# First attention: the row of maxima of three key tiles laid into their banks by ScalarE instead of added by TensorE

## The chip, the cores and the metric

The kernel runs on one core of one Trainium2 chip. The core has five engines that run their own instruction streams and meet in semaphores: TensorE (PE; PEld is its load of weights), VectorE (DVE), ScalarE (ACT), GpSimd (POOL) and SyncE (SP), which here only issues transfers. SBUF is the working memory, PSUM holds what TensorE accumulates, in eight banks of 512 fp32 columns by 128 partitions. The metric is the device time of one launch in microseconds (us).

## What is computed

Four layers with residual connections over x of shape (2, 1024, 256): a cross attention with 16 heads of 64, a mixture of experts, a second attention, and a quantised feed-forward. The change is in the first attention only:

```python
def _L0_xattn_ref(x, latents, mask, g1, b1, g2, b2, Wq, Wkv, Wout):
    # latents = layernorm(x of the model): 1024 queries; x = ctx_1024: 77 keys
    xn = layer_norm(x, g1, b1)
    ln_lat = layer_norm(latents, g2, b2)
    q = ln_lat @ Wq
    kv = jnp.concatenate([xn, ln_lat], axis=1) @ Wkv        # 77 + 1024 keys
    k, v = jnp.split(kv, 2, axis=-1)
    weight = jnp.einsum('bhld,bhnd->bhln', q * scale, k * scale)
    weight = jnp.where(full_mask[:, None, None, :], weight, neg)
    weight = jax.nn.softmax(weight.astype(jnp.float32), axis=-1)
    out = jnp.einsum('bhln,bhnd->bhld', weight, v)
    return out.reshape(b, l, heads * dim_head) @ Wout
```

## The kernel before

`attention_phase` runs eight pairs of heads (a hardware loop), and in each pair four units (`UNITS`, j = 0 to 3, written out): two batches of two blocks of 512 queries. Units with j = 1 and 3 are called odd here, those with j = 0 and 2 even; an even unit also projects three pieces of keys (jobs `k`) for the next batch or pair. A unit works on nine key tiles (`NKT`): eight of 128 keys and a last one (tile 8) with the 77 context keys.

Scores are made with keys on partitions and 512 queries in columns, both heads of the pair at once in the two banks of one `sc` buffer; there are two such buffers, `(j * NKT + t) % 2`. To be as exact as fp32, a score is a sum of matmuls in a reduced format: high by high, high by low, low by high. A fourth term, ones by `qm`, adds the negative maximum of each query, so that ScalarE's exponential needs no bias that differs by column. Each term is one matmul for each head, on the upper or lower 64 rows, and the two go together. ScalarE takes `sc` to `probs` (six slots), GpSimd adds the nine `probs` of a unit up in `acc` (the softmax's denominators), and TensorE multiplies them with the values (job `v`) into `po`.

The maxima of unit u + 1 are found during unit u: sixteen `max` jobs (a matmul of 128 queries by 512 keys into one of three side banks, and a reduction of 512 columns by VectorE), two short ones for the context keys (`cmax`), the negated maximum of all (`negmax`), and its transpose (`turn`), which VectorE copies to `maxrow`, 8 partitions by 128: partition 4h + t holds queries 128t to 128t + 127 of head h. SP then moves these rows by two transfers into one partition each of `qm` (`row_of_maxima`), and counts them in `row_in`, for which TensorE waits ahead of the unit's first scores. `sum`, `inv` and `out` finish the unit before: the column sums of `acc`, their transpose for the reciprocals, and the product with `Wout`.

`unit_order(j)` writes out the order of these jobs; every engine takes from it what is its own. TensorE waits ahead of tile t's scores until the exponential of tile t - 2 has left their buffer (`exp_done`), and ahead of a side job until its bank is free (`side_done`); of a pair of `max` jobs it waits for both banks.

Of the kernel before, what the change touches and what calls it, by code (L numbers as in the profile page):

```python
# [57 lines left out]
def f32(ap):  # L58

    return ap.bitcast(F32)  # L60
# [376 lines left out]

SIDE = ("max", "cmax", "q", "k", "turn", "sum", "inv", "out")  # L440
PAIRED = ("max", "cmax", "out")


def unit_order(j):
    m = [("max", i) for i in range(16)]
    s, v = [("s", t) for t in range(NKT)], [("v", t) for t in range(NKT)]
    k = [[("k", i)] if j % 2 == 0 else [] for i in range(3)]
    out = [("out", i) for i in range(4)]
    first = [s[0], *m[0:2], s[1], *m[2:4], s[2], *m[4:6], *k[0], s[3], *m[6:8], s[4], *m[8:10], ("sum", 0), *v[0:4]]
    second = [("inv", 0), s[5], *m[10:12], s[6], *m[12:14], *k[1], s[7], *m[14:16], *v[4:7]]  # L450
    third = [("cmax", 0), ("cmax", 1), s[8], ("turn", 0), *out[0:2], *k[2], ("q", (j + 2) % UNITS), *out[2:4], *v[7:9]]
    return first + second + third


def attention_phase(nc, wraw, wrest, par_in, wout, mask, mask_cols, yh, yl, ctx_h, ctx_l, v_dram, x, ident):
# [24 lines left out]
    with ExitStack() as stack:  # L480
# [17 lines left out]
        o_sum = al.sb("o_sum", [P, 2 * P])  # L498
        ones = al.sb("ones", [P, QUARTER])
        onesr = al.sb("onesr", [P, P], F32R)  # L500
        mx = al.sb("mx", [P, 8, 3])
        negmax = al.sb("negmax", [P, 8])
        maxrow = al.sb("maxrow", [8, P], F32R)
# [20 lines left out]
        high_done = al.sem("high_done")  # L524
        negmax_done = al.sem("negmax_done")
        row_in = al.sem("row_in")
        sc_ready = al.sem("sc_ready")
        exp_done = al.sem("exp_done")
        pv_done = al.sem("pv_done")
# [9 lines left out]
        @block.sync  # L539
        def _(sp):  # L540
            sp.dma_start(keep_u[:, :, :], mask.unsqueeze(0).to_broadcast([P, B, C])).then_inc(mask_in, 16)
            sp.dma_start(mcol_u[0:C, :], mask_cols).then_inc(mask_in, 16)

            def load_values(b, pair):
                rows = v_dram[b * (NKT - 1):(b + 1) * (NKT - 1), :, ds(pair * P, P)]
                sp.dma_start(v[b][:, 0:NKT - 1, :], rows.rearrange("t p n -> p t n")).then_inc(v_in[b], 16)
                sp.dma_start(v[b][0:C, NKT - 1, :], v_dram[NT + b, 0:C, ds(pair * P, P)]).then_inc(v_in[b], 16)

            def row_of_maxima(n, slot):

                sp.wait_ge(side_done, n + 1)
                for h in range(2):
                    sp.dma_start(f32(qm[slot][h * DH:h * DH + 1, :]).rearrange("o (t p) -> o t p", p=P),
                                 f32(maxrow[4 * h:4 * h + 4, :])).then_inc(row_in, 16)

            load_values(0, 0)
            load_values(1, 0)
            sp.dma_start(wo[:, :, :], wout.rearrange("(n p) d -> p n d", p=P)).then_inc(wo_in, 16)
            sp.wait_ge(qm_zero, 2)
            row_of_maxima(PRO - 2, 0)  # L560

            def pair(p, last):
                n = 0
                for j in range(UNITS):
                    for kind, i in plan[j]:
                        if kind == "turn":
                            row_of_maxima(p * JOBS + (PRO + n), (j + 1) % 2)
                        n += 1
                    if j % 2 and not last:

                        sp.wait_ge(pv_done, (p * UNITS + j + 1) * NKT + PSLOTS)
                        load_values(j // 2, p + 1)

            with sp.Fori(0, PAIRS - 1) as p:
                pair(p, False)
            pair(PAIRS - 1, True)
            sp.wait_ge(row_in, (PAIRS * UNITS + 1) * 32)

# [32 lines left out]
        def _(act):  # L611
# [28 lines left out]
            with act.Fori(0, PAIRS) as p:  # L640
                for j in range(UNITS):
# [3 lines left out]
                    def exponentials(t):  # L645
# [8 lines left out]
                        if t < NKT - 1:  # L654
                            nc.scalar.activation(dst, src, ACT.Exp).then_inc(exp_done, 1)  # L655
                        else:
                            nc.scalar.activation(dst, src, ACT.Exp, bias=mcol[0:C, j // 2:j // 2 + 1]).then_inc(exp_done, 1)  # L657

                    for kind, i in orders[j]:
                        if kind == "s":  # L660
# [116 lines left out]
        def _(pe):  # L777
# [56 lines left out]
            def scores(j, t):  # L834
                rows = P if t < NKT - 1 else CP - 1
                dst = sc[(j * NKT + t) % 2]
                k_h, k_l, q_h, q_l, q_m = kh[j // 2], kl[j // 2], qh[j % 2], ql[j % 2], qm[j % 2]
                keys = slice(t * P, t * P + rows)
                terms = ((k_h, keys, q_h), (k_h, keys, q_l), (k_l, keys, q_h), (onesr, slice(0, rows), q_m))
                for m, (kk, cols, qq) in enumerate(terms):  # L840
                    for h in range(2):
                        last = pe.matmul(dst[0:rows, h, :], kk[rows_of[h], cols], qq[rows_of[h], :],  # L842
                                         start=(m == 0), stop=(m == 3))
                last.then_inc(sc_ready, 1)

            def values(j, t):
# [21 lines left out]
            with pe.Fori(0, PAIRS) as p:  # L868
                n = 0
                for j in range(UNITS):  # L870
                    u = p * UNITS + j

                    def scores_of(t):
                        g = u * NKT + t

                        pe.wait_ge(exp_done, g + 1)
                        scores(j, t)


# [1471 lines left out]
```

## Time and profile before

| | |
|---|---|
| three runs, median (lowest to highest) | 1554.08 us (1552.02 to 1554.7) |
| the profiled execution, its own time | 1564.55 us |
| its span in the profile | 1562.8 us |
| units of the first attention | 32, from about 109 to 1020 us |
| busy over the span: TensorE, VectorE, ScalarE, GpSimd | 1339.6, 974.6, 676.9, 710.0 us |
| scores with `qm` (line 842) | 576 matmuls |

Busy time of TensorE is modelled for pipelined matmuls, so a matmul's listed length overlaps the next one's; the distance of two starts is what one costs. An instruction's idle time ahead of it stands in brackets with what ended it.

### The profile page before, as it was taken

The numbers are of one execution on the slowest core, as the hardware profiler recorded it, in microseconds if no ns is written. First come the engines' busy times: TensorE is split into PE (matmuls) and PEld (weight loads), VectorE is DVE, ScalarE is ACT, GpSimd is POOL, SyncE is SP. The second block draws the span as 40 slices with busy tenths as digits, with TensorE's granted clock in tenths as the row PEclk, the third lists the DMA queues.
The fourth block names the chain that finished last, engine by engine and source line by source line (L and its number), as shares of the span: only waits on it lengthen the run. The fifth ranks groups of instructions, "written<-read, shape, count | busy, mean of one in ns | idle before, by whom it ended". The sixth has DMA issues, their size and how long they took to land. (4 is left out here: it accounts for less than half of the span.)

```text
span 1562.8 us, 24542 instructions
## 1 busy us (share of the span) xinstructions
PE 1339.6 (86%) x8338; PEld 830.5 (53%) x8349; DVE 974.6 (62%) x1751; ACT 676.9 (43%) x897; POOL 710.0 (45%) x323
## 2 busy tenths in 40 slices
PE   6969999999999999999999999979996767579208
PEld 4745555555555555555555555547665555468108
DVE  5265565556656656555656556563886598565984
ACT  5224343444443444343444344335554433347753
POOL 3416667577576675666675676632001322100000
PEclk9979999999999999999999999989997788889659
DMA  5420000000000000000000000032002000000001
GB/s 200 177 58 1 16 15 0 15 15 0 15 15 0 15 15 15 0 16 6 11 15 15 0 15 0 0 107 75 1 1 94 1 1 1 1 1 0 0 1 55
DMA packets 38122, 38.49 MB, mean 25 GB/s; under 512 B 2606, under 2 KB 34714, under 8 KB 38068
## 3 DMA queue, kind: packets, MB, share of 16 engines
q1 hardware_dynamic: 38068, 37.75, 7.3%
q8 instruction: 36, 0.59, 0.2%
q14 instruction: 18, 0.15, 0.0%
HBM read 26.49 MB, written 11.12 MB: 24 GB/s over the span
## 5 line engine op out<-in xcount | busy, mean ns | idle before, releaser
L607 POOL TENSOR_TENSOR att_acc<-att_acc,att_probs 128x1024 f32<-128x1024 f32 (+1 forms) x224 | 531.2, 2371 | 86.9 <-ACT att_probs L655 46.7
L711 DVE TENSOR_REDUCE att_mx<-att_side 128x1 f32<-128x512 f32 x528 | 339.0, 686 | 88.2 <-PE att_side L801 87.1
L655 ACT ACTIVATE att_probs<-att_sc 128x1024 f32<-128x1024 f32 x256 | 261.8, 1025 | 227.9 <-PE att_sc L842 219.6
L850 PE MATMUL att_po<-att_probs,att_v 128*64 128x512 f32 (+1 forms) x1152 | 268.5, 601 | 0.0
L602 POOL TENSOR_TENSOR att_acc<-att_probs 128x1024 f32<-128x1024 f32 x32 | 76.6, 2394 | 245.1 <-ACT att_probs L655 245.1
L850 PEld LDWEIGHTS att_po<-att_probs,att_v 128*64 128x64 f32 (+1 forms) x1152 | 74.2, 136 | 143.1 <-issue 133.2
L737 DVE SCALAR_TENSOR_TENSOR res_x<-att_side,att_o_inv,res_x 128x256 f32<-128x256 f32 x264 | 115.6, 479 | 35.6 <-PE att_side L830 25.3
L842 PE MATMUL att_sc<-att_qh,att_kh 64*128 64x512 f32 (+1 forms) x576 | 126.5, 434 | 7.0 <-ACT att_probs L655 2.8
L801 PE MATMUL att_side<-att_kh,att_qh 64*128 64x512 f32 x528 | 123.6, 463 | 6.6 <-DVE att_mx L711 5.4
L842 PE MATMUL att_sc<-att_qm,att_onesr 64*128 64x512 f32 (+1 forms) x576 | 115.1, 392 | 0.6 <-issue 0.6
L842 PE MATMUL att_sc<-att_qh,att_kl 64*128 64x512 f32 (+1 forms) x576 | 115.5, 396 | 0.0
L842 PE MATMUL att_sc<-att_ql,att_kh 64*128 64x512 f32 (+1 forms) x576 | 114.4, 392 | 0.0
L2256 PE MATMUL ffn_pm<-ffn_wt_h,res_yh 128*128 128x256 f32 x96 | 28.1, 292 | 66.1 <-DVE res_yl L2203 66.1
L657 ACT ACTIVATE att_probs<-att_sc,att_mcol 77x1024 f32<-77x1024 f32 x32 | 35.5, 1109 | 113.0 <-PE att_sc L842 113.0
L830 PE MATMUL att_side<-att_wop,att_o_raw 64*128 64x256 f32 x528 | 80.0, 398 | 5.2 <-DVE res_x L737 3.8
L842 PEld LDWEIGHTS att_sc<-att_qh,att_kh 64*128 64x128 f32 (+1 forms) x576 | 53.6, 181 | 55.2 <-issue 47.1
L801 PEld LDWEIGHTS att_side<-att_kh,att_qh 64*128 64x128 f32 x528 | 50.2, 186 | 59.7 <-DVE att_mx L711 52.2
L1549 POOL TENSOR_TENSOR nar_pr<-nar_pr,nar_tot 128x1232 f32<-128x1232 f32 x16 | 35.9, 2247 | 88.4 <-DVE nar_tot L1710 88.4
L797 PE MATMUL att_side<-res_yh,att_wh 128*128 128x512 f32 x136 | 62.7, 461 | 14.5 <-ACT att_wl L622 9.8
L1983 POOL PARTITION_ALL_REDUCE ffn_scale<-ffn_peak x5 | 2.1, 426 | 155.4 <-DVE ffn_peak L2120 123.3
L1147 ACT ACTIVATE moe_hidden<-moe_pup 128x512 bf16<-128x512 f32 (+1 forms) x96 | 50.0, 594 | 47.0 <-PE moe_pup L1384 47.0
L731 DVE RECIPROCAL att_o_inv<-att_side 128x8 f32<-128x8 f32 x33 | 6.9, 208 | 101.4 <-PE att_side L824 101.4
(314 smaller groups left out, 2444.8 us busy)
## 6 DMA issues: line engine op xcount, KB each, us to landing
v_scratch<-val_vs SPq DMA_DIRECT2D x16, 512.0 KB
att_v<-v_scratch SPq DMA_DIRECT2D x16, 512.0 KB
moe_raw<-w_upT SPq DMA_DIRECT2D x2, 1408.0 KB
res_x<-x SPq DMA_DIRECT2D x4, 512.0 KB, 6.7
moe_raw<-w_downT SPq DMA_DIRECT2D x2, 1024.0 KB, 6.4
out<-res_x SPq DMA_DIRECT2D x4, 512.0 KB, 2.9
att_qm<-att_maxrow SPq DMA_DIRECT2D x66, 2.0 KB
wv_raw<-L_xattn_Wkv SPq DMA_DIRECT2D x1, 1024.0 KB
```

What stands on the lines that cost most here:

```text
L602: nc.gpsimd.tensor_tensor(a[:, :, :], probs[(j * NKT) % PSLOTS][:, :, :], slot[:, :, :], ALU.add).then_inc(acc_done, 2)
L607: nc.gpsimd.tensor_tensor(a[0:rows, :, :], a[0:rows, :, :], slot[0:rows, :, :], ALU.add).then_inc(acc_done, 1)
L655: nc.scalar.activation(dst, src, ACT.Exp).then_inc(exp_done, 1)
L711: nc.vector.tensor_reduce(mx[:, 4 * head + tile, half:half + 1], bank[:, :], AX.X, ALU.max).then_inc(side_done, 1)
L737: last = nc.vector.scalar_tensor_tensor(out=x[:, tile + at, :], in0=bank[:, at * D:(at + 1) * D], scalar=o_inv[:, 4 * head + local + at:4 ...
L797: last = pe.matmul(bank[:, 0:w], wt[:, k, s, :], rhs, start=(m == 0), stop=(m == 5))
L801: last = pe.matmul(bank[:, :], qh[unit % 2][rows, tile * P:(tile + 1) * P], kh[kslot][rows, half * TB:(half + 1) * TB], start=True, stop=True)
L830: last = pe.matmul(bank[:, tile * D:(tile + 1) * D], o_raw[rows, local * P:(local + 1) * P], wop[rows, :], start=(tile == 0), stop=True, s ...
L842: last = pe.matmul(dst[0:rows, h, :], kk[rows_of[h], cols], qq[rows_of[h], :], start=(m == 0), stop=(m == 3))
L850: last = pe.matmul(po[rows_of[h], :], v[j // 2][0:rows, t, rows_of[h]], pr[0:rows, h, :], start=(t == 0), stop=(t == NKT - 1), skip_group_ ...
L1147: nc.scalar.activation(hidden[n % 2][0:HR[i], i, :], pup[i][0:HR[i], :], ACT.Relu).then_inc(relu_done, 1)
L1549: nc.gpsimd.tensor_tensor(p, p, tot[n % 2][:, :].unsqueeze(2).to_broadcast([P, H1, C]), ALU.mult).then_inc(norm_done, 1)
```

## The change

The fourth term falls away for tiles 4, 5 and 8. Instead SP brings the maxima by eight more transfers to all 128 partitions of a new tile `mlaid` (two heads by 512 queries): each reads one partition of `maxrow`, 128 numbers, 128 times over. ScalarE copies `mlaid` into the `sc` buffer of tiles 4 and 5 after the exponential of tile 3, and into that of tile 8 after the exponential of tile 6. TensorE's matmuls then accumulate onto what lies there (`start=False`), and wait for these copies (`laid`). ScalarE waits once a unit for all eight transfers (`mlaid_in`). The order of a unit changes too: scores in groups of four, four and one tiles (before: five, three and one), with values of three tiles behind the first group and of four behind the second (before: four and three).

```diff
@@ -437,6 +437,9 @@
 
 
 
+
+LAY_AFTER = {3: (4, 5), 6: (8,)}
+LAID = tuple(t for after in LAY_AFTER.values() for t in after)
 SIDE = ("max", "cmax", "q", "k", "turn", "sum", "inv", "out")
 PAIRED = ("max", "cmax", "out")
 
@@ -446,8 +449,8 @@
     s, v = [("s", t) for t in range(NKT)], [("v", t) for t in range(NKT)]
     k = [[("k", i)] if j % 2 == 0 else [] for i in range(3)]
     out = [("out", i) for i in range(4)]
-    first = [s[0], *m[0:2], s[1], *m[2:4], s[2], *m[4:6], *k[0], s[3], *m[6:8], s[4], *m[8:10], ("sum", 0), *v[0:4]]
-    second = [("inv", 0), s[5], *m[10:12], s[6], *m[12:14], *k[1], s[7], *m[14:16], *v[4:7]]
+    first = [s[0], *m[0:2], s[1], *m[2:4], s[2], *m[4:6], *k[0], s[3], *m[6:8], ("sum", 0), *v[0:3]]
+    second = [("inv", 0), s[4], *m[8:10], s[5], *m[10:12], *k[1], s[6], *m[12:14], s[7], *m[14:16], *v[3:7]]
     third = [("cmax", 0), ("cmax", 1), s[8], ("turn", 0), *out[0:2], *k[2], ("q", (j + 2) % UNITS), *out[2:4], *v[7:9]]
     return first + second + third
 
@@ -498,6 +501,7 @@
         o_sum = al.sb("o_sum", [P, 2 * P])
         ones = al.sb("ones", [P, QUARTER])
         onesr = al.sb("onesr", [P, P], F32R)
+        mlaid = al.sb("mlaid", [P, 2, TB])
         mx = al.sb("mx", [P, 8, 3])
         negmax = al.sb("negmax", [P, 8])
         maxrow = al.sb("maxrow", [8, P], F32R)
@@ -524,6 +528,8 @@
         high_done = al.sem("high_done")
         negmax_done = al.sem("negmax_done")
         row_in = al.sem("row_in")
+        mlaid_in = [al.sem(f"mlaid_in{h}") for h in range(2)]
+        laid = al.sem("laid")
         sc_ready = al.sem("sc_ready")
         exp_done = al.sem("exp_done")
         pv_done = al.sem("pv_done")
@@ -546,25 +552,34 @@
                 sp.dma_start(v[b][:, 0:NKT - 1, :], rows.rearrange("t p n -> p t n")).then_inc(v_in[b], 16)
                 sp.dma_start(v[b][0:C, NKT - 1, :], v_dram[NT + b, 0:C, ds(pair * P, P)]).then_inc(v_in[b], 16)
 
-            def row_of_maxima(n, slot):
+            def row_of_maxima(n, slot, last):
 
                 sp.wait_ge(side_done, n + 1)
                 for h in range(2):
                     sp.dma_start(f32(qm[slot][h * DH:h * DH + 1, :]).rearrange("o (t p) -> o t p", p=P),
                                  f32(maxrow[4 * h:4 * h + 4, :])).then_inc(row_in, 16)
+                if last:
+                    return
+
+
+                for h in range(2):
+                    for t in range(4):
+                        sp.dma_start(mlaid[:, h, t * P:(t + 1) * P],
+                                     f32(maxrow[4 * h + t:4 * h + t + 1, :]).unsqueeze(1).to_broadcast([1, P, P])
+                                     ).then_inc(mlaid_in[h], 16)
 
             load_values(0, 0)
             load_values(1, 0)
             sp.dma_start(wo[:, :, :], wout.rearrange("(n p) d -> p n d", p=P)).then_inc(wo_in, 16)
             sp.wait_ge(qm_zero, 2)
-            row_of_maxima(PRO - 2, 0)
+            row_of_maxima(PRO - 2, 0, False)
 
             def pair(p, last):
                 n = 0
                 for j in range(UNITS):
                     for kind, i in plan[j]:
                         if kind == "turn":
-                            row_of_maxima(p * JOBS + (PRO + n), (j + 1) % 2)
+                            row_of_maxima(p * JOBS + (PRO + n), (j + 1) % 2, last and j == UNITS - 1)
                         n += 1
                     if j % 2 and not last:
 
@@ -655,6 +670,16 @@
                             nc.scalar.activation(dst, src, ACT.Exp).then_inc(exp_done, 1)
                         else:
                             nc.scalar.activation(dst, src, ACT.Exp, bias=mcol[0:C, j // 2:j // 2 + 1]).then_inc(exp_done, 1)
+                        for under in LAY_AFTER.get(t, ()):
+
+                            if under == LAID[0]:
+                                for h in range(2):
+                                    act.wait_ge(mlaid_in[h], u * 64 + 64)
+                                act.wait_ge(exp_done, g + 1 + 2)
+                            elif under == LAID[-1]:
+                                act.wait_ge(exp_done, g + 1 + 2)
+                            nc.scalar.activation(sc[(j * NKT + under) % 2][:, :, :], mlaid[:, :, :],
+                                                 ACT.Copy).then_inc(laid, 1)
 
                     for kind, i in orders[j]:
                         if kind == "s":
@@ -836,11 +861,14 @@
                 dst = sc[(j * NKT + t) % 2]
                 k_h, k_l, q_h, q_l, q_m = kh[j // 2], kl[j // 2], qh[j % 2], ql[j % 2], qm[j % 2]
                 keys = slice(t * P, t * P + rows)
-                terms = ((k_h, keys, q_h), (k_h, keys, q_l), (k_l, keys, q_h), (onesr, slice(0, rows), q_m))
+                terms = [(k_h, keys, q_h), (k_h, keys, q_l), (k_l, keys, q_h)]
+                if t not in LAID:
+                    terms.append((onesr, slice(0, rows), q_m))
                 for m, (kk, cols, qq) in enumerate(terms):
                     for h in range(2):
                         last = pe.matmul(dst[0:rows, h, :], kk[rows_of[h], cols], qq[rows_of[h], :],
-                                         start=(m == 0), stop=(m == 3))
+                                         start=(m == 0 and t not in LAID), stop=(m == len(terms) - 1),
+                                         skip_group_check=(t in LAID))
                 last.then_inc(sc_ready, 1)
 
             def values(j, t):
@@ -873,7 +901,10 @@
                     def scores_of(t):
                         g = u * NKT + t
 
-                        pe.wait_ge(exp_done, g + 1)
+                        if t not in LAID:
+                            pe.wait_ge(exp_done, g + 1)
+                        else:
+                            pe.wait_ge(laid, u * len(LAID) + (LAID.index(t) + 1))
                         scores(j, t)
```

TensorE, in the second unit of the loop (j = 1): the end of the first group, from the last pair of maxima to the next maxima behind it. Lines 842 (before) and 869 (now) are scores, 801 and 826 maxima, 819 and 844 the sums of `acc`, 850 and 878 values, 824 and 849 the transpose of the sums. Before:

```order
L801 MATMUL att_side<-att_kh,att_qh 128x512 x2
L882 REGISTER_ALU
L814 REGISTER_ALU
L819 MATMUL att_side<-att_acc,att_ones 32x256 x4
L850 MATMUL att_po<-att_probs,att_v 64x512 x8
L882 REGISTER_ALU
L822 REGISTER_ALU
L824 MATMUL att_side<-res_ident,att_o_sum 128x128 x2
L842 MATMUL att_sc<-att_qh,att_kh 128x512 x2
L842 MATMUL att_sc<-att_ql,att_kh 128x512 x2
L842 MATMUL att_sc<-att_qh,att_kl 128x512 x2
L842 MATMUL att_sc<-att_qm,att_onesr 128x512 x2
```

Now:

```order
L844 MATMUL att_side<-att_acc,att_ones 32x256 x4
L878 MATMUL att_po<-att_probs,att_v 64x512 x4
L950 REGISTER_ALU
L878 MATMUL att_po<-att_probs,att_v 64x512 x2
L913 REGISTER_ALU
L847 REGISTER_ALU
L849 MATMUL att_side<-res_ident,att_o_sum 128x128 x2
L907 ISA
L869 MATMUL att_sc<-att_qh,att_kh 128x512 x2
L869 MATMUL att_sc<-att_ql,att_kh 128x512 x2
L869 MATMUL att_sc<-att_qh,att_kl 128x512 x2
L913 REGISTER_ALU
```

Values of three tiles (six matmuls) instead of four stand between the groups, the scores behind them are tile 4's instead of tile 5's, and they have three pairs.

ScalarE, the same unit, now (670 are exponentials, 681 the copies): the exponential of tile 3, then two copies, then tiles 4 to 6, then the third copy. Before, the exponentials stood there alone.

```order
L670 ACTIVATE att_probs<-att_sc 128x1024
L677 ISA
L678 REGISTER_ALU
L681 ACTIVATE att_sc<-att_mlaid 128x1024 x2
L663 REGISTER_ALU
L670 ACTIVATE att_probs<-att_sc 128x1024 x2
L663 REGISTER_ALU
L670 ACTIVATE att_probs<-att_sc 128x1024
L680 REGISTER_ALU
L681 ACTIVATE att_sc<-att_mlaid 128x1024
```

The copies stand in front of the exponentials of tiles 4 and 7 in ScalarE's order.

SP, in the second unit of a pair, now; before, the row of line 567 was not there:

```order
L559 DMA att_qm<-att_maxrow 1x4x128 x2
L567 DMA att_mlaid<-att_maxrow 128x1x128 x8
L586 ISA
L552 ISA
L552 DMA att_v<-v_scratch 128x8x128
```

The eight transfers stand behind the two rows of `qm` and ahead of the load of values for the next pair.

## Rows read from the trace of the kernel before

**Rows 1.** Table of stretches; us: start:end length, busy (instructions), clock, DMA share, GB/s
```profile
400.00:500.00 100.00, 97.67 (x627) 52.34 (x625) 59.53 (x113) 40.62 (x46) 68.67 (x30) 1.00 0.02 6
...
681.00:688.00 7.00, 6.36 (x30) 4.17 (x27) 3.10 (x5) 2.97 (x3) 1.89 (x1) 0.53 0.08 22
```

**Rows 2.** Groups of instructions by line and shape, 120 to 1000 us
```profile
L711 DVE TENSOR_REDUCE att_mx<-att_side 128x1 f32<-128x512 f32 x486 | 312.0, 686 | 82.1 <-PE att_side L801 81.0
L655 ACT ACTIVATE att_probs<-att_sc 128x1024 f32<-128x1024 f32 x244 | 249.5, 1025 | 219.2 <-PE att_sc L842 211.2
```

**Rows 3.** TensorE in order of time, odd unit: start us, length us, instruction
```profile
424.13 0.50 PE L842 MATMUL att_sc<-att_qh,att_kh 64*128 64x512 f32 x2
...
425.17 0.39 PE L801 MATMUL att_side<-att_kh,att_qh 64*128 64x512 f32 x2
425.40 0.40 PE L842 MATMUL att_sc<-att_qh,att_kh 64*128 64x512 f32 x2
...
428.92 0.50 PE L801 MATMUL att_side<-att_kh,att_qh 64*128 64x512 f32 x2
...
430.87 0.64 PE L819 MATMUL att_side<-att_acc,att_ones 128*32 128x256 f32 x8 [0.17 <-DVE att_mx L711]
...
435.39 0.50 PE L842 MATMUL att_sc<-att_qh,att_kh 64*128 64x512 f32 x2
...
439.32 2.79 PE L850 MATMUL att_po<-att_probs,att_v 128*64 128x512 f32 x12
442.04 0.65 PE L806 MATMUL att_side<-att_kh,att_qh 64*128 64x78 f32 x8
...
443.86 0.27 PE L811 MATMUL att_side<-res_ident,att_negmax 128*8 128x128 f32 x1 [0.20 <-DVE att_negmax L719]
...
450.20 0.50 PE L842 MATMUL att_sc<-att_qh,att_kh 64*128 64x512 f32 x2
```

**Rows 4.** VectorE in order of time, the same unit
```profile
425.60 6.43 DVE L711 TENSOR_REDUCE att_mx<-att_side 128x1 f32<-128x512 f32 x10 [1.01 <-PE att_side L801]
...
444.26 0.28 DVE L725 CAST att_maxrow<-att_side 8x128 fp32r<-8x128 f32 x1 [0.46 <-PE att_side L811]
```

**Rows 5.** TensorE in order of time, the even unit behind it
```profile
457.38 0.39 PE L801 MATMUL att_side<-att_kh,att_qh 64*128 64x512 f32 x2
...
459.23 0.64 PE L819 MATMUL att_side<-att_acc,att_ones 128*32 128x256 f32 x8 [0.18 <-DVE att_mx L711]
...
463.75 0.50 PE L842 MATMUL att_sc<-att_qh,att_kh 64*128 64x512 f32 x2
...
466.56 0.50 PE L797 MATMUL att_side<-res_yh,att_wh 128*128 128x512 f32 x1
...
468.15 0.50 PE L842 MATMUL att_sc<-att_qh,att_kh 64*128 64x512 f32 x2
...
469.51 2.80 PE L850 MATMUL att_po<-att_probs,att_v 128*64 128x512 f32 x12
...
480.92 0.50 PE L842 MATMUL att_sc<-att_qh,att_kh 64*128 64x512 f32 x2
```

**Rows 6.** VectorE in order of time, the even unit
```profile
457.08 0.69 DVE L747 TENSOR_TENSOR att_kl<-att_side,att_kh 128x512 fp32r<-128x512 f32 x1 [0.94 <-ACT att_kh L631]
...
474.48 0.28 DVE L725 CAST att_maxrow<-att_side 8x128 fp32r<-8x128 f32 x1 [0.48 <-PE att_side L811]
```

**Rows 7.** SP in order of time, the two row transfers of the odd unit
```profile
444.57 1.21 SPq L553 DMA_DIRECT2D att_qm<-att_maxrow  x2
```

**Rows 8.** DMA, 445.7 to 445.9 us, 40 slices of 5 ns, first row transfer
```profile
GB/s 0 0 0 0 0 0 0 0 0 0 0 0 0 0 0 0 0 0 0 102 0 0 0 103 0 0 0 103 0 0 0 103 0 0 0 1 0 0 0 0
```

**Rows 9.** DMA, 450 to 456 us, loads: packets, MB, share of 16 engines
```profile
q1 hardware_dynamic: 1128, 0.56, 32.0%
```

**Rows 10.** DMA, 81 to 83.2 us, slices of 55 ns, mask broadcast first
```profile
GB/s 0 0 11 11 14 11 17 14 11 17 12 14 14 12 17 11 12 17 11 79 79 40 18 30 87 173 39 8 21 46 61 146 133 105 121 139 180 279 251 261
```

**Rows 11.** TensorE in order of time, the unit that starts at 680.36
```profile
680.36 0.51 PE L842 MATMUL att_sc<-att_qh,att_kh 64*128 64x512 f32 x2 [2.43 <-issue]
```

## What is predicted

> **What bounds the kernel now.** I read the table of stretches first [rows 1]: in a hundred microseconds from the middle of the attention loop TensorE is busy for 97.7, at the full granted clock (1.00), and VectorE, ScalarE and GpSimd for 60, 41 and 69. The 32 units of this loop stand between about 109 and 1020 us, so the unit is what counts, and TensorE's order sets it. But a busy share does not say that each TensorE instruction costs its own length. For that I read TensorE's rows in one odd unit and one even unit beside VectorE's [rows 3 to 6]. The odd unit runs from 424.13 to 450.20 (26.07 us), the even one from there to 480.92 (30.72 us). Two matmuls on the two halves of the rows go together; such a pair takes 0.23 us (425.17 to 425.40 [rows 3]). A key tile of scores is four pairs, then one pair of maxima: 5 x 0.23 = 1.16 us. From the pair of maxima at 425.17 to the one three tiles later at 428.92 there are 3.75 us, or 1.25 a tile. VectorE says why: its ten reductions follow each other without a break, 6.43 us, 0.643 each [rows 4], or 1.29 a tile. There are three side banks, and two must be free before a pair of maxima. So inside a group of tiles VectorE is the pace, and a matmul taken away there is partly paid back as a wait for a bank.
>
> **What the change takes from TensorE.** Three pairs a unit, one each of tiles 4, 5 and 8: 3 x 0.23 x 32 = 22 us if all of it came through. Place by place:
>
> Tile 8 gives nothing. The transpose of the maxima behind it waits for VectorE's last maximum: 0.20 us of idle at 443.86 with that releaser, 1.82 us after the short maxima at 442.04 [rows 3]. These 1.82 us are matmuls of the maxima, reductions and the negated maximum; scores of tile 8 lie inside them. One pair less makes the idle 0.43 us.
>
> Tiles 4 and 5, odd unit. The sum now follows the pair at 428.92. It needs the bank of the sixth reduction, 425.60 + 6 x 0.643 = 429.46 [rows 4], so it starts at about 429.54. Before, sum, four tiles of values and the turn of the sums took 435.39 - 430.87 = 4.52 us; a tile of values takes 0.91 (three from 439.32 to 442.04), so with three tiles 3.61: scores of tile 4 start at 433.15. Counted from there: its maxima at 0.81 (1.04 in a full tile, 425.17 - 424.13, less a pair), their first reduction from 1.24 (0.43 later, as 425.60 follows 425.17) to 1.93 (0.686 each [rows 2]). The second pair would be ready at 1.74 but needs that bank: 1.98. With a gap of 0.35 behind a pair that waited, tile 6 starts at 2.33, tile 7 at 3.6, values at 4.96, that is at 438.11. One more tile of values, and we are where 439.32 was, at 439.02: 0.3 us gained, not 0.46.
>
> Even unit. The sum follows 457.38 and waits for the subtraction of the keys, 457.08 + 0.69 = 457.77 [rows 6], so 457.85; before 463.75 - 459.23 = 4.52, now 3.61: tile 4 at 461.46. From there 0.81, 1.98, the key job at 2.60 (it waits for the second reduction, 1.24 + 1.29), 1.59 for it (466.56 to 468.15 [rows 5]), tile 6 at 4.19, last maxima at 6.40, values at 6.83: 468.29, with one more tile 469.20 against 469.51: 0.3 us again. Together 32 x 0.3 = 9.6 us. This is what the change is worth if its new operand is there in time.
>
> **What it adds to ScalarE.** Three copies of 1024 elements a unit. No row has ScalarE writing scores' banks; its exponential of 1024 elements, from such a bank, takes 1.03 us [rows 2]. The bounds are nothing, if it hides, and 2 x 1.03 us a unit, if neither of the first two did. After tile 3 the exponential and two copies need 3 x 1.1 from about 429.1, until 432.4; tile 4 starts at 433.15 and tile 5 a microsecond later. The cover is sum and values; I take 0 for copies whose data is there. The third copy has the four tiles of values as cover.
>
> **What it adds to the queues.** Behind each pair of row transfers SP issues eight more: 512 KB a unit, 1024 pieces of 512 bytes. ScalarE waits for all of them in front of its first copy, and exponentials 4 to 7 stand behind that copy, as does TensorE with tile 4. When do they land? VectorE's cast of the maxima ends at 444.26 + 0.28 = 444.54 [rows 4]; SP issues at 444.57, two in 1.21 us [rows 7], and the first pieces move at 445.80 [rows 8], 1.23 us after their issue. The third transfer is therefore issued 1.21 us later, and its pieces begin 2.47 us after the cast. All ten are issued in 6 us, so issue is not the limit: the pieces are. Three rows price a piece:
> - Pieces that come from different places and go to all partitions: 1128 in 32.0% of 16 engines over 6 us, 27 ns each, 16 at a time [rows 9]. By that 1024 pieces need 1.7 us.
> - The row transfers, the only ones here from SBUF to SBUF: four pieces of 512 bytes from four partitions into one, and their marks stand four slices of 5 ns apart [rows 8]: one each 20 ns, though engines are free. By that 1024 need 20.5 us.
> - The broadcast of the context mask, 154 bytes read again and again from one place in HBM: 11 to 17 GB/s in slices of 55 ns for a microsecond [rows 10], so about 12 ns a piece, with the engines nearly idle. By that 12.3 us.
>
> What is new is that every piece of a transfer is read from one partition. The first row has nothing like it; the other two have one end, or one source, in one place, and there pieces come one after another. I take the nearest, SBUF to SBUF and 512 bytes: 20 ns, 20.5 us; bounds 1.7 and 1024 x 27 ns = 27.6 us. The Trainium skill, page "SBUF — State Buffer", section "Door 1: The DMA port swizzle", says that transfer bandwidth goes by how many of 16 ports the partitions reach, and that partitions 0 to 3 are all one port, 27 GB/s. As an estimate from that page, 512 KB would need 19.3 us and the total below would be some 38 us less; the 20 ns of the row agree with it, though no run here shows a source in one partition.
>
> So all has landed 2.47 + 20.5 = 23.0 us after the cast, and tile 4 can start 24.15 after it (wake-up 0.1, copy 1.03). An even unit's cast ends at 474.48 + 0.28 = 474.76 [rows 6]; the next, odd, unit starts at 480.92 [rows 5] and wants tile 4 at + 9.02 (433.15 - 424.13): 489.94. It gets it at 498.91: TensorE stands for 9.0 us. An odd unit's cast ends at 444.54, its successor wants tile 4 at 461.46 and gets it at 468.69: 7.2 us. Over 16 of each: 259 us. What is late next is all behind tile 4; sum and values stand ahead of it. Loads of the values queue behind these pieces by some 17 us, but are wanted two units later.
>
> The clock. In this trace TensorE once stood for 2.43 us (680.36 [rows 11]) and from 681 to 688 its granted clock was 0.53 [rows 1], nearly all at the lower level, 1.2 GHz: up to 3.3 us lost. A wait of 7 to 9 us may spend part of such a stretch while nothing runs. Between 0 and 3.3 us a unit I take 1.0: 32 us.
>
> **Sum.** -9.6 + 259 + 32 = +281 us. The profiled execution took 1564.6 us (span 1562.8) and would take 1846; it is 10.5 us above the median of the three runs, 1554.1, from which I get 1835. That is the prediction.
>
> **Rivals.**
> 1. The pieces are spread as in [rows 9], or at least not slower than 12 ns: the operand is in time. Landing 2.47 + 12.3 = 14.8 after the cast, tile 4 at 15.95; even units want it 16.9 after the cast, odd ones 15.2: 0 and 0.8 us of waits. At 1.7 us none. Total 1544 (no wait) to 1557. This is the one on the other side: it decides from 11.9 ns a piece downward, where the waits of the odd units (0.6 us) cost what the change gives. For it: engines are free, and [rows 9] has 16 at once. Against it: [rows 8] and [rows 10].
> 2. The two heads' rows are read side by side (they lie in partitions 0 to 3 and 4 to 7), since the later four transfers start 2.4 us behind: 2.47 + 2.4 + 10.2 = 15.1, odd units wait 1.1, even ones 0: 1554.1 - 9.6 + 18 = 1562. Against it: transfers of one queue go in order through the same engines. A partial overlap lies between this and the forecast.
> 3. All of TensorE's 22 us is saved, for the case that reductions are no limit: 1532. The 1.29 us of reductions a tile speak against it [rows 4].
> 4. The pieces go one at a time at their full 27 ns: 7.1 us more a unit, 2060. The 20 ns in [rows 8] speak against it.
>
> **Chances.** Forecast, 17 to 23 ns a piece, about 1730 to 1900: 0.62. Between, with rival 2 and the slow end of rival 1, 1555 to 1730: 0.17, of which 0.04 is within 0.2% of before (about what a measurement of this kernel can tell from no change). In time and faster (rivals 1 and 3): 0.19. Rival 4: 0.02. Range 1555 to 1900; the forecast's own is 1730 to 1900. Faster 0.19, same 0.04, slower 0.77.
>
> **What the changed profile would show.** A wait of ScalarE for a transfer ahead of the first copy of each unit, 7 to 10 us, and one of like size of TensorE ahead of tile 4's scores: the late operand. In rival 1 ScalarE has none, and the scores of tile 4 start 9.0 us into an odd unit. DMA pieces of 512 bytes at 25 GB/s for 20 us of each unit show the pace; over 200 GB/s for 3 us refute it. The transpose behind tile 8 still 1.8 us after the short maxima: tile 8 gives nothing. Copies near 1.0 us: ScalarE's price. A granted clock below 1 behind the waits: the 32 us. I am wrong if pieces read from one partition go to many engines at once.

## The result: 254 us slower, because the operand is there only 22 us after the maxima are

The changed kernel took 1807.32 us (median of 4 runs, 1804.06 to 1813.19), the kernel before 1553.05 us beside it (4 runs, 1546.87 to 1554.7). The ratio is 1.1638, with a 95% interval of 1.1602 to 1.1674. Forecast were 1835 us and a range of the forecast's own of 1730 to 1900. Among the runs below, the fourth of spread (1754.58 us, granted clock 0.728 in the mean where its others have 0.94) is in a slower state of the chip, and stays out of its time and ratio.

The page of the changed kernel's profiled execution (span 1811.3 us). The first line gives busy time, share of the span and instructions of each engine; PEclk the granted clock in 40 slices, in tenths; q1 packets, MB and share of 16 engines; the last two are groups with busy time and mean ns of one, and behind the bar the idle time ahead of them with what ended it:
```profile
PE 1370.1 (76%) x8146; PEld 855.3 (47%) x8157; DVE 974.2 (54%) x1751; ACT 769.7 (42%) x993; POOL 709.1 (39%) x323
...
PEclk9979988999889988998899889888899988889858
...
q1 hardware_dynamic: 74932, 54.55, 27.6%
...
L869 PE MATMUL att_sc<-att_qh,att_kh 64*128 64x512 f32 (+1 forms) x576 | 146.5, 504 | 220.6 <-ACT att_sc L681 215.5
...
L681 ACT ACTIVATE att_sc<-att_mlaid 128x1024 f32<-128x1024 f32 x96 | 96.1, 1022 | 281.5 <-DMA att_mlaid<-att_maxrow 280.5
```
The last two lines hold most of the result. ScalarE stood 280.5 us for transfers of `att_mlaid`, and TensorE 215.5 us for ScalarE's copies: of 254 us, 215.5 are this one wait. Before there was no such wait.

One unit shows it. Here are ScalarE, SP and TensorE in order of time in an odd unit, with VectorE's cast that starts it all (start, length, instruction, and in brackets the idle time before it and its releaser):
```profile
506.73 0.28 DVE L750 CAST att_maxrow<-att_side 8x128 fp32r<-8x128 f32 x1 [0.46 <-PE att_side L836]
```
```profile
507.04 1.35 SPq L559 DMA_DIRECT2D att_qm<-att_maxrow  x2
508.44 13.60 SPq L567 DMA_DIRECT2D att_mlaid<-att_maxrow  x8
```
```profile
518.23 1.02 ACT L670 ACTIVATE att_probs<-att_sc 128x1024 f32<-128x1024 f32 x1 [0.25 <-PE att_sc L869]
528.82 1.97 ACT L681 ACTIVATE att_sc<-att_mlaid 128x1024 f32<-128x1024 f32 x2 [9.56 <-DMA att_mlaid<-att_maxrow]
```
```profile
513.25 0.50 PE L869 MATMUL att_sc<-att_qh,att_kh 64*128 64x512 f32 x2
...
522.01 0.44 PE L849 MATMUL att_side<-res_ident,att_o_sum 128*128 128x128 f32 x2
529.90 0.80 PE L869 MATMUL att_sc<-att_qh,att_kh 64*128 64x512 f32 x2 [7.45 <-ACT att_sc L681]
...
540.57 0.65 PE L831 MATMUL att_side<-att_kh,att_qh 64*128 64x78 f32 x8
542.38 0.27 PE L836 MATMUL att_side<-res_ident,att_negmax 128*8 128x128 f32 x1 [0.44 <-DVE att_negmax L744]
548.72 0.50 PE L869 MATMUL att_sc<-att_qh,att_kh 64*128 64x512 f32 x2
```
The cast ends at 507.01 and the copies start at 528.82, 21.8 us later. TensorE was done with what stands ahead of tile 4 at 522.45 and waited until 529.90. The unit took 35.47 us where [rows 3] show 26.07.

The transfers themselves, 507 to 527 us in 40 slices of 0.5 us: DMA busy share in tenths, then what was moved:
```profile
DMA  0000037668576676767767677666767677675646
GB/s 0 0 4 0 4 24 30 26 27 29 18 29 28 26 27 23 27 28 28 27 22 28 26 29 91 40 28 27 26 22 25 25 28 27 24 28 22 28 22 28
```
The 16 engines have packets open for six or seven tenths of the time, some ten pieces at once, and yet mostly 22 to 30 GB/s is all that moves, for some 19 us (the stream ends at about 528.4). There is one burst, 91 GB/s in one slice at 519; the experiments tell what it is.

And the clock behind the wait, in the table of stretches (start:end, length, busy of PE, PEld, DVE, ACT, POOL, granted clock, DMA share, GB/s):
```profile
522.00:524.00 2.00, 0.44 (x4) 0.20 (x2) 0.21 (x1) 0.00 (x0) 2.00 (x1) 1.00 0.71 26
524.00:526.00 2.00, 0.00 (x0) 0.00 (x0) 0.00 (x0) 0.00 (x0) 0.08 (x1) 0.84 0.67 25
526.00:528.00 2.00, 0.00 (x0) 0.00 (x0) 0.00 (x0) 0.00 (x0) 0.00 (x0) 0.50 0.45 25
530.00:535.60 5.60, 5.60 (x26) 4.34 (x28) 2.58 (x4) 3.01 (x4) 2.76 (x2) 0.50 0.00 0
535.60:540.00 4.40, 4.40 (x26) 1.82 (x24) 2.57 (x4) 2.82 (x3) 4.32 (x2) 1.00 0.00 0
```
The granted clock falls during the wait, from 1.00 to 0.50 (1.2 GHz), and stays there for 5.6 us after TensorE works again. In that stretch it starts 26 matmuls, in the 4.4 us behind it as many. The values of the second group start at 536.98:
```profile
536.98 3.65 PE L878 MATMUL att_po<-att_probs,att_v 128*64 128x512 f32 x16
```

### The profile page after: what moved, and what is told of

It is laid out like the page before. It is cut to its first block and busy times, and to the rows that moved or that the text cites. A ratio compares the mean times of both kernels' runs of the same rounds, so it can differ in the third digit from the quotient of the medians.

```text
span 1811.3 us, 24670 instructions
## 1 busy us (share of the span) xinstructions
PE 1370.1 (76%) x8146; PEld 855.3 (47%) x8157; DVE 974.2 (54%) x1751; ACT 769.7 (42%) x993; POOL 709.1 (39%) x323
## 5 line engine op out<-in xcount | busy, mean ns | idle before, releaser
L869 PE MATMUL att_sc<-att_qh,att_kh 64*128 64x512 f32 (+1 forms) x576 | 146.5, 504 | 220.6 <-ACT att_sc L681 215.5
L670 ACT ACTIVATE att_probs<-att_sc 128x1024 f32<-128x1024 f32 x256 | 261.0, 1022 | 100.5 <-PE att_sc L869 97.9
L681 ACT ACTIVATE att_sc<-att_mlaid 128x1024 f32<-128x1024 f32 x96 | 96.1, 1022 | 281.5 <-DMA att_mlaid<-att_maxrow 280.5
L869 PEld LDWEIGHTS att_sc<-att_qh,att_kh 64*128 64x128 f32 (+1 forms) x576 | 63.8, 217 | 274.2 <-ACT att_sc L681 223.1
L826 PE MATMUL att_side<-att_kh,att_qh 64*128 64x512 f32 x528 | 132.4, 497 | 6.6 <-DVE att_mx L736 5.4
L869 PE MATMUL att_sc<-att_ql,att_kh 64*128 64x512 f32 (+1 forms) x576 | 131.3, 450 | 0.0
L869 PE MATMUL att_sc<-att_qh,att_kl 64*128 64x512 f32 (+1 forms) x576 | 131.1, 450 | 0.0
L826 PEld LDWEIGHTS att_side<-att_kh,att_qh 64*128 64x128 f32 x528 | 58.4, 217 | 54.8 <-DVE att_mx L736 46.3
L739 DVE TENSOR_REDUCE att_mx<-att_side 128x4 f32<-128x312 f32 x66 | 28.8, 477 | 92.3 <-PE att_side L831 92.3
L869 PE MATMUL att_sc<-att_qm,att_onesr 64*128 64x512 f32 x384 | 77.1, 396 | 0.0
L869 PEld LDWEIGHTS att_sc<-att_qh,att_kl 64*128 64x128 f32 (+1 forms) x576 | 64.0, 217 | 17.5
```

The lines of the kernel that those rows point to most:

```text
L681: nc.scalar.activation(sc[(j * NKT + under) % 2][:, :, :], mlaid[:, :, :], ACT.Copy).then_inc(laid, 1)
L826: last = pe.matmul(bank[:, :], qh[unit % 2][rows, tile * P:(tile + 1) * P], kh[kslot][rows, half * TB:(half + 1) * TB], start=True, stop=True)
```

## The experiments

**Theory:** the pieces of a transfer whose source is one partition share one limit, however many engines hold them, and that limit depends on where the source lies. **Rivals:** the sheer volume of 512 KB in pieces of 512 bytes is the limit; or one partition is; or the transfers of a queue follow each other strictly; and on TensorE's side, that the new order or the new copies cost the time. The experiments that leave something out or change it say so. The first four kernels ran together; the kernel before took 1553.67 us beside them (median of 7). The last four ran together as well, beside 1555.3 us (median of 23).

**spread.** Changed kernel; the eight transfers take the same bytes, in the same pieces, from a constant tile that lies in all 128 partitions. The scores of tiles 4, 5 and 8 then get a wrong last term.
```
-  f32(maxrow[4 * h + t:4 * h + t + 1, :]).unsqueeze(1).to_broadcast([1, P, P])
+  f32(onesr[:, :])
```


> The eight transfers read a constant tile in all 128 partitions instead of one partition of the maxima (same bytes, pieces, issue, waits and copies; what is added to the scores of tiles 4, 5 and 8 is then the constant 1, not the negative maximum). If the place of the source sets the pace (my theory: reads of four neighbouring partitions share one way out, some 27 GB/s), the pieces go many at a time, the operand has landed 7 to 9 us after the cast of the maxima, ScalarE and TensorE wait for it no longer, and the kernel takes what the change was worth by my sum: 1544 us, 1538 to 1550. If a piece costs 19 ns wherever it is read (cost of the queue, of descriptors or of writing SBUF from SBUF), it stays at 1807 us. If issue of ten transfers is the limit, it stays within 30 us of 1807.

It took 1545.91 us (median of three runs, 1540.69 to 1546.61), ratio 0.9935 (0.9911 to 0.9959). The view of `att_mlaid` (instructions, who waited, landing; durations in ns as minimum, median, maximum), and the transfers in slices of 0.5 us from 498:
```profile
L567 SPq DMA_DIRECT2D att_mlaid<-att_onesr x256: 525/601/633, 106.9 to 985.1; - x128
L681 ACT ACTIVATE att_sc<-att_mlaid x96: 1009/1028/1030, 117.4 to 999.2; 128x1024 f32<-128x1024 f32 x96
...
DMA to landing us min/median/max: 1.8/1.9/3.7
```
```profile
GB/s 0 0 4 2 2 131 128 72 66 128 131 109 49 105 131 42 201 232 326 253 74 0 0 0 0 0 0 0 0 0 0 0 0 0 0 0 0 0 0 0
```
No engine waits for the transfers any more. Each lands 1.9 us behind its issue, and 66 to 131 GB/s is what SP's issue of 601 ns a transfer lets through (the higher figures from 506 us on are loads of the values). Volume, size of a piece, number of transfers, the queue, and ScalarE's copies are all the same as in the changed kernel: only the place that is read differs, and with it 261 us are gone. What is left is faster than before, and no TensorE wait for a copy is left, so the copies hide. The rival that all 22 us come through falls too. The short matmuls of the maxima mark the same place in each unit; here are three in a row in spread, then in the kernel before:
```profile
412.84 0.65 PE L831 MATMUL att_side<-att_kh,att_qh 64*128 64x78 f32 x8
...
439.21 0.65 PE L831 MATMUL att_side<-att_kh,att_qh 64*128 64x78 f32 x8
...
469.12 0.65 PE L831 MATMUL att_side<-att_kh,att_qh 64*128 64x78 f32 x8
```
```profile
415.44 0.65 PE L806 MATMUL att_side<-att_kh,att_qh 64*128 64x78 f32 x8
...
472.24 0.65 PE L806 MATMUL att_side<-att_kh,att_qh 64*128 64x78 f32 x8
```
Two units take 56.28 us instead of 56.80: 0.26 a unit, 8.3 us over all 32, where the three pairs of matmuls are worth 22.

spread also shows what TensorE takes at the full clock from tile 4's first scores to the values of the second group in an odd unit:
```profile
486.93 0.50 PE L869 MATMUL att_sc<-att_qh,att_kh 64*128 64x512 f32 x2
...
491.90 3.65 PE L878 MATMUL att_po<-att_probs,att_v 128*64 128x512 f32 x16
```
These are 4.97 us. In the changed kernel's unit the same stretch takes 7.08 (529.90 to 536.98), partly at 0.50: the clock costs 2.1 us there.

**in_turn.** Changed kernel; only the order of the eight transfers differs, so that sources in partitions 0 to 3 and 4 to 7 take turns.
```
-  for h in range(2):
-      for t in range(4):
+  for t in range(4):
+      for h in range(2):
```


> The same eight transfers, heads in turn: partitions 0, 4, 1, 5, 2, 6, 3, 7 instead of 0 to 7. In the trace of the changed kernel the pace is 25 to 28 GB/s all along, with one burst where the transfers go from partition 3 to partition 4, and none where they go from one partition to the next below it. Group theory (a limit for each four partitions): two groups are read side by side, 40 to 54 GB/s, all landed 12 to 15 us after the cast; 1543 to 1565 us. If the limit lies with the single partition, or with the queue, order changes nothing: 1800 to 1813 us.

It took 1542.99 us (1540.83 to 1546.05), ratio 0.9937 (0.9921 to 0.9954). Transfers in slices of 0.5 us from 497, and the row of ScalarE's waits, 150 to 1000 us (total, times, longest):
```profile
GB/s 0 0 4 4 2 33 26 27 47 79 74 38 27 49 82 50 49 34 53 66 51 45 41 41 187 212 273 288 187 104 12 0 0 0 0 0 0 0 0 0
```
```profile
ACT att_sc L681 <- DMA att_mlaid<-att_maxrow: 26.5, 15, 1.8
```
From 509 us on, loads of the values mix with it. In the unit before no load follows; here are 473 to 484.2 us in slices of 0.28:
```profile
GB/s 4 29 33 29 26 27 26 48 75 95 57 73 46 27 27 27 53 115 51 57 33 59 37 37 35 62 82 51 66 31 59 48 27 27 62 125 48 24 26 11
```
The stream is now 10.8 us long (10.6 ns a piece): stretches of about 27 GB/s take turns with stretches of 46 to 125, in which two neighbours of the queue are read at the same time. So a queue does not work off its transfers strictly one by one; it is two neighbours from the same few partitions that hinder each other. The burst of the changed kernel comes halfway through its stream, where its order passes from partition 3 to partition 4, the one pair of neighbours of that kind that it has; from 0 to 1, 1 to 2 and so on there is none. A limit of the single partition would have let those overlap as well. ScalarE still waits a little in every other unit, up to 1.8 us, but no matmul of TensorE waits for a copy: sum and values cover that. The order of two loops is worth 264 us.

**apart.** Changed kernel; the eight maxima lie four partitions apart (0, 4, 8 and so on to 28), otherwise as it is. The transpose and VectorE's cast then handle 32 rows, and the two transfers into `qm` read rows four partitions apart.
```
-  negmax = al.sb("negmax", [P, 8])
-  maxrow = al.sb("maxrow", [8, P], F32R)
+  negmax = al.sb("negmax", [P, 32])
+  maxrow = al.sb("maxrow", [32, P], F32R)
...
-  f32(maxrow[4 * h + t:4 * h + t + 1, :]).unsqueeze(1).to_broadcast([1, P, P])
+  f32(maxrow[16 * h + 4 * t:16 * h + 4 * t + 1, :]).unsqueeze(1).to_broadcast([1, P, P])
```


> The transpose of the maxima gets 32 columns, so that the eight rows come to lie four partitions apart (0, 4, ... 28); order of the transfers as in the change. Group theory: each transfer reads another group, an engine that is done with one goes on with the next, 2 to 4 groups are read at once: landed 7 to 12 us after the cast, 1540 to 1552 us, faster than the kernel before. Single partition or queue as the limit: 1800 to 1813 us. The wider transpose and cast cost under 0.05 us a unit.

It took 1547.70 us (1546.03 to 1548.43), ratio 0.9957 (0.9941 to 0.9974). Transfers in slices of 0.5 us from 496, and their landing:
```profile
GB/s 0 0 0 4 4 6 31 28 27 51 146 74 74 32 48 68 84 89 78 46 50 146 208 297 278 202 87 30 0 0 0 0 0 0 0 0 0 0 0 0
```
```profile
DMA to landing us min/median/max: 3.5/4.0/4.9
```
Each transfer alone still begins at 27 to 31 GB/s, and neighbours overlap further: landing takes 4.0 us instead of 9.4, nobody waits. Nothing but the place of eight rows has changed, with the wider transpose and cast that put them there. Why it is some 5 us slower than in_turn, though its transfers land sooner, no row that I read tells; that stays open.

**four_rows.** Changed kernel; each transfer reads partitions 0 to 3 (or 4 to 7) in turn, 32 times, instead of one partition 128 times. The rows of `mlaid` then hold maxima of the wrong tiles. It asks whether the single partition is the limit or its group.
```
-  f32(maxrow[4 * h + t:4 * h + t + 1, :]).unsqueeze(1).to_broadcast([1, P, P])
+  f32(maxrow[4 * h:4 * h + 4, :]).unsqueeze(1).to_broadcast([4, 32, P])
```


> Each of the eight transfers reads four neighbouring partitions 32 times over instead of one 128 times over (same bytes; the maxima then lie with other queries than theirs in tiles 4, 5 and 8). Group theory: the four share one way out, 25 to 28 GB/s as now, 1800 to 1815 us. If the single partition is the limit: up to four times as fast, no wait left, 1540 to 1570 us.

It took 1951.35 us (one run). Slices of 0.75 us from 516:
```profile
DMA  0001111111111111112111111111113884320000
GB/s 0 4 8 20 23 22 22 24 23 24 23 23 25 23 23 22 22 22 39 22 22 20 20 21 20 22 22 22 22 21 87 215 236 97 111 66 21 0 0 0
```
Four partitions are no faster than one: 20 to 25 GB/s. The time expected (1800 to 1815) was missed: the pace is lower than the changed kernel's, not the same. The busy row says why it isn't the same experiment: one to two tenths instead of six or seven, about three engines at a time instead of ten. I read this as the four rows of the source being dealt to four engines. A piece then takes 68 ns (median), and the 1024 of a unit take 23.2 us, one each 22.6 ns. Alone, this run would leave open that four engines can't do more. Against that stands the price of [rows 9]: at 27 ns a piece four engines would move 76 GB/s, so these wait for something that they share. That it is the four partitions, and not each one, is shown by where the changed kernel and in_turn overlap; this run agrees with it, with two things changed at once.

**regroup.** Kernel before; only the order of the changed kernel (groups of four, four and one), with all terms on TensorE.
```
-  s[3], *m[6:8], s[4], *m[8:10], ("sum", 0), *v[0:4]]
+  s[3], *m[6:8], ("sum", 0), *v[0:3]]
...
-  *m[14:16], *v[4:7]]
+  *m[14:16], *v[3:7]]
```


> The kernel before with the change's order alone (groups of four, four and one, values of three and four tiles), all nine terms kept, nothing laid. By my schedule of an odd unit the scores of tile 4 would start at 433.15 instead of 429.25, and values of the last group within 0.05 us of where they were: no change, 1551 to 1556 us. If the order were what gives the 8 us of the kernels whose operand is in time, 1546 us.

1551.76 us (12 runs), ratio 0.9983 (0.9962 to 1.0005): no difference that can be told. The order by itself costs and brings nothing beyond that interval.

**no_term_8.** Kernel before, without the maxima's term in tile 8 (its scores lack the maxima).
```
+  if t != NKT - 1:
+      terms.append((onesr, slice(0, rows), q_m))
```


> The kernel before without the fourth term in tile 8 only (its scores lack the maximum). My step: the transpose behind it waits for VectorE's negated maximum, 1.8 us after the short maxima, so one pair less is idle time: 0, at most 1 us, 1552 to 1555 us, the idle ahead of the transpose 0.43 instead of 0.20 us. If TensorE's own work were the limit there: 32 x 0.23 = 7 us less, 1546.

1553.13 us (12 runs), ratio 0.9989 (0.9976 to 1.0003). TensorE at the transpose of the maxima, between 440 and 445 us:
```profile
441.97 0.65 PE L806 MATMUL att_side<-att_kh,att_qh 64*128 64x78 f32 x8
...
443.79 0.27 PE L811 MATMUL att_side<-res_ident,att_negmax 128*8 128x128 f32 x1 [0.44 <-DVE att_negmax L719]
```
The transpose still follows 1.82 us behind the short maxima, as in [rows 3], and the idle before it has grown from 0.20 to 0.44: the pair that is gone has turned into a wait. The interval alone would allow up to 0.24%, 3.7 us; it is this row that says that nothing comes through.

**narrow and narrow_no_terms.** Kernel before with VectorE's sixteen big reductions a unit over 128 of 512 columns (a smaller sample of the keys for the maxima), and the same with the changed kernel's order and without the terms of tiles 4, 5 and 8 (their scores lack the maxima). They ask what the removed matmuls are worth once VectorE is out of the way.
```
-  nc.vector.tensor_reduce(mx[:, 4 * head + tile, half:half + 1], bank[:, :], AX.X,
+  nc.vector.tensor_reduce(mx[:, 4 * head + tile, half:half + 1], bank[:, 0:P], AX.X,
...
+  if t not in (4, 5, 8):
+      terms.append((onesr, slice(0, rows), q_m))
```


> The kernel before with VectorE's reductions over 128 of 512 columns (the maxima are those of a quarter of the keys), about 0.3 us each instead of 0.686. My step: inside a group of tiles the reductions are the pace, 1.25 to 1.29 us a tile against 1.16 for TensorE. Then a tile falls to 1.16 us, sum and last values no longer wait for a reduction (0.2 us), and a unit loses 0.5 to 0.9 us: 1524 to 1538 us. If the 1.28 us were a restart of TensorE's own, it stays at 1553.

> The same narrow reductions, the change's order, and no fourth term in tiles 4, 5 and 8 (nothing laid either). Against the run with narrow reductions alone: if reductions took back what tiles 4 and 5 gave, more than 0.25 us a unit comes through now, 0.3 to 0.46 us (ScalarE's exponentials at 1.03 us may keep a part), 10 to 15 us in all. If something else holds it, 8 us or less, as in the kernels with the operand in time.

narrow took 1527.10 us, ratio 0.9825 (0.9803 to 0.9846); narrow_no_terms 1517.26 us, ratio 0.9762 (0.9742 to 0.9782). Groups of narrow, 120 to 1000 us, then VectorE's rows in a group of tiles:
```profile
L711 DVE TENSOR_REDUCE att_mx<-att_side 128x1 f32<-128x128 f32 x502 | 122.7, 286 | 191.5 <-PE att_side L801 190.3 <-issue 0.2
```
```profile
418.11 0.49 DVE L711 TENSOR_REDUCE att_mx<-att_side 128x1 f32<-128x128 f32 x2 [1.02 <-PE att_side L801]
419.29 0.49 DVE L711 TENSOR_REDUCE att_mx<-att_side 128x1 f32<-128x128 f32 x2 [0.69 <-PE att_side L801]
420.45 0.49 DVE L711 TENSOR_REDUCE att_mx<-att_side 128x1 f32<-128x128 f32 x2 [0.68 <-PE att_side L801]
```
In [rows 4] ten reductions follow each other without a break; here two of them come every 1.17 us, and VectorE waits 0.68 us in between. The tile's period is TensorE's 5 x 0.23 us now. The narrower reductions were worth 28 us: more than the three matmul pairs together.

The removed terms then give 9.8 us (1527.10 - 1517.26), not the 22 of three pairs, and just less than the 10 to 15 expected. Tile 8 was shown to give nothing, which leaves 32 x 0.46 = 14.7. TensorE of narrow_no_terms in tiles 4 and 5, and ScalarE's exponentials of them:
```profile
421.87 0.41 PE L844 MATMUL att_sc<-att_qh,att_kl 64*128 64x512 f32 x2
422.10 0.41 PE L801 MATMUL att_side<-att_kh,att_qh 64*128 64x512 f32 x2
422.47 0.50 PE L844 MATMUL att_sc<-att_qh,att_kh 64*128 64x512 f32 x2
422.81 0.39 PE L844 MATMUL att_sc<-att_ql,att_kh 64*128 64x512 f32 x2
```
```profile
421.39 1.95 ACT L655 ACTIVATE att_probs<-att_sc 128x1024 f32<-128x1024 f32 x2 [3.77 <-PE att_sc L844]
```
The exponential of tile 4 runs from 421.39 for half of 1.95 us, to 422.37, and tile 6, which needs its bank, starts at 422.47, 0.1 us behind it, and not at 422.33, 0.23 behind the pair of maxima. A tile of four pairs takes 0.92 us and an exponential about a microsecond: ScalarE is the next pace. 32 x 0.14 = 4.5 us less leaves 10.2. But its second pair, at 422.81, is 0.25 late, and by that 6.7 would be left; 9.8 came, in between. That it is the bank is read from these times of one unit; no kernel tried it with another.

## Why the prediction was right in its mechanism, and where its terms were off

- **The bound and tile 8.** narrow shows that VectorE's reductions set the pace inside a group, and no_term_8 that tile 8 gives nothing; the changed kernel's transpose stands 1.81 us behind the short maxima at 540.57 with 0.44 of idle, against 1.8 and 0.43.
- **The gain.** 9.6 us were worked out, 0.3 a unit. spread has the operand in time and shows 0.26 a unit, 8.3 us; its median is 7.8 below the kernel before (1553.67 - 1545.91). A little less than said.
- **The copies at nothing.** This held, as far as times can tell: 1022 ns each, and hidden in spread, in_turn and apart.
- **The late operand.** The right place and the right wait, sized 20% too high. A unit's wait was put at 8.1 us in the mean, and is 215.5 / 32 = 6.7 (7.6 in odd and 5.9 in even units, where 9.0 and 7.2 were foretold). In the unit shown, 9.0 were expected and 7.45 came. 1.26 of the difference is the landing: a stream of about 18.8 us, 18.4 ns a piece rather than 20, so that tile 4 started 22.89 us behind the cast and not 24.15 (whose parts, 23.0, 0.1 and 1.03, add up to 24.1); the burst at the change from partition 3 to 4 is part of that. The other 0.26 is that TensorE got to the wait later (522.45 - 507.01 = 15.44 instead of 15.18). So this term is the one that was mis-sized: 259 foretold, 215.5 measured.
- **Why 20 ns.** The price came from four pieces that the row transfer reads from four neighbouring partitions [rows 8], and the sentence on what is new, that every piece comes from one partition, was only a part of the truth. four_rows is no faster with four neighbours than the changed kernel with one; in_turn and apart show that another place of the next transfer's source is what helps. So 20 ns were close to the 18.4 measured because the row that was picked read from the same four partitions, which the forecast's own argument did not ask for: by that argument alone, the nearness is luck.
- **A sign of being wrong that showed.** The prediction called itself wrong "if pieces read from one partition go to many engines at once". They do: some ten engines have a piece open at once, each for 209 ns in the median, where [rows 9] have 27 ns. The pace is that of the forecast all the same. What holds it is not that the pieces take turns, one behind the other, but a limit that they share.
- By the Trainium skill, page "SBUF — State Buffer", section "Door 1: The DMA port swizzle", partitions 0 to 3 are one port of 27 GB/s; the estimate from it was some 38 us below the sum, 1797 us; 1807.32 came. The trace agrees: 25 to 28 GB/s. The same section puts partitions 4 to 7 on another port, and the 47 to 82 GB/s of in_turn, in stretches where both are read, agree with it.
- **The clock.** 1.0 us a unit was taken. In the unit shown, 35.47 - 26.07 - 7.45 and the 0.26 gained leave 2.2 us; over all, 254.3 - 215.5 + 8.3 leave 47 us, or 1.5 a unit. The stretch from tile 4's scores to the second group's values shows it directly, 7.08 us against 4.97 in spread; added up over all 32 units of both traces, these stretches are 50 us longer. So 32 us were too low by a third.
- **Sum.** Foretold -9.6 + 259 + 32 = 281; found -8.3 + 215.5 + 47 = 254. A wait put 44 us too long and a clock term 15 too short cancelled in part; that the total missed by 27 and not by 44 is luck.
- **Rival 2** was refused with "transfers of one queue go in order through the same engines". In the changed kernel that held, apart from its one burst. As a rule it is refuted by in_turn, whose neighbours overlap. Rival 4's 27 ns a piece did not come (18.4). Rival 2's own mechanism, the two sides read side by side, is what in_turn brings about; it needed the order of the loops, which the forecast did not look at.
- **Rival 1** has the condition that in_turn brings about: 10.6 ns a piece, below the 11.9 from which the operand is in time, and 1543 us came where 1544 were given for no wait. The threshold itself no run tried from close by.

## What to carry to other kernels

When a transfer reads few partitions, price it by the partitions that it and its neighbours in the queue read, not by its bytes or by how many engines are free; a row of the trace with the same source shows the pace. Then look at the order: two neighbours from different groups of partitions overlap, and swapping two loops turned 16% slower into 0.6% faster here (in_turn, the fastest of the versions that leave nothing out). And before matmuls are taken away, ask which engine sets the period of a tile; here it was VectorE, then TensorE, then, as far as one unit's times tell, ScalarE, within 0.3 us of each other.

## What the runs showed of the hardware that was not expected

- One partition read 128 times comes at 25 to 28 GB/s with some ten engines at it, four neighbours read 32 times each at 20 to 25 with about three. More engines on the same few partitions bring little.
- An issue on SP, 0.6 us where transfers drain, takes longer when they back up: the median of the changed kernel's 256 is 1.96 us, in in_turn 0.95 and in apart 0.75. From the view of `att_mlaid` of the changed kernel:
```profile
L567 SPq DMA_DIRECT2D att_mlaid<-att_maxrow x256: 537/1964/2729, 107.7 to 1250.9; - x128
```
- The granted clock still was 0.50 for 5.6 us of unbroken matmuls behind a wait of 7.45 us: the pace in the changed kernel's first tile of them is 0.42 to 0.59 us from pair to pair, against 0.23 at full clock.
```profile
529.90 0.80 PE L869 MATMUL att_sc<-att_qh,att_kh 64*128 64x512 f32 x2 [7.45 <-ACT att_sc L681]
530.49 0.63 PE L869 MATMUL att_sc<-att_ql,att_kh 64*128 64x512 f32 x2
530.91 0.63 PE L869 MATMUL att_sc<-att_qh,att_kl 64*128 64x512 f32 x2
```
